# Low parts of the last layer's attention weights split between VectorE and GpSimd, with a new order of steps

## What was changed

For tiles 1 and 3 of the last layer the step `lp` is done by VectorE and no longer by GpSimd. The operation, its operands and its semaphores are the same. All plans have new times, and so a new order. The plan of one batch now ends at 253.6 where it ended at 263.6, and its first masks stand at 7.4 where they stood at 14.5. The distance between batches is 61.831 where it was 61.830. Shown are the plans of GpSimd and SyncE, the end of VectorE's, and the new step. The other plans have the same steps as before with new times.

```diff
 POOL_PLAN = """
...
-    189.459:ad:2:3 193.189:rs:3:0 195.070:rs:3:1 228.071:lp:3:0 230.291:lp:3:1 233.072:wl:3:0 236.080:lp:3:2
-    240.157:wl:3:1 241.254:lp:3:3 244.761:wl:3:2 245.505:wl:3:3 252.032:ad:3:0 256.495:ad:3:1 257.042:ad:3:2
-    259.361:ad:3:3
...
+    184.882:ad:2:3 185.761:rs:3:0 187.532:rs:3:1 219.521:lp:3:0 220.279:wl:3:0 227.104:lp:3:2 228.940:wl:3:1
+    231.916:wl:3:2 232.967:wl:3:3 246.709:ad:3:0 246.817:ad:3:1 252.607:ad:3:2 253.399:ad:3:3
 """
 SP_PLAN = """
-    0.000:la:0:0 18.478:lx:0:0 107.698:td:3:0 263.627:ou:3:0
+    0.000:la:0:0 9.682:lx:0:0 173.209:td:3:0 253.583:ou:3:0
 """
...
 DVE_PLAN = """
-    194.409:av:3:1 194.882:nm:3:0 195.070:nm:3:1 196.261:lo:4:0 200.260:lo:4:1 216.254:qq:3:0 222.480:qq:3:1
-    222.674:qq:3:2 225.382:iv:3:0 228.381:qq:3:3 229.964:iv:3:1 232.879:iv:3:2 239.068:iv:3:3 252.032:om:3:0
-    255.674:om:3:1 256.805:om:3:2 257.452:om:3:3
...
+    186.640:av:3:1 186.697:nm:3:0 189.188:nm:3:1 190.316:lo:4:0 193.043:lo:4:1 208.010:qq:3:0 211.745:qq:3:1
+    212.624:iv:3:0 212.801:qq:3:2 222.125:iv:3:1 223.978:qq:3:3 225.091:iv:3:2 227.582:lp:3:1 228.262:iv:3:3
+    234.931:lp:3:3 242.147:om:3:0 245.775:om:3:1 247.890:om:3:2 249.067:om:3:3
...
+                elif what == "lp":
+                    dve.wait_ge(pt_ready[s], 12 * n + 8 + t + 1)
+                    dve.tensor_tensor(pl[s][:, t, :], prob[s][:, t, :], edge[s][:, t, :].bitcast(F32),
+                                      ALU.subtract).then_inc(pl_ready[s], 1)
```

More of the change, by code:

```diff
@@ L19 @@
 GAT_OF_LAYER = {0: 0, 1: 1, 3: 2}
[L24 to L29, removed]
@@ L30 @@
-DVE_PREPARE = [(23.38, 'g0', 0), (25.70, 'g1', 0), (33.46, 'g3', 0)]
-POOL_PREPARE = [(36.50, 'lo3', 0), (44.93, 'cl', 0), (44.95, 'cl', 1), (44.97, 'cl', 2), (44.99, 'cl', 3)]
-PE_PLAN = """
[L33 to L41, removed]
+STARTS = [0.000, 61.831, 123.662, 185.493, 247.324, 309.155, 370.986, 432.817, 494.648, 556.479, 618.310,
+          680.141, 741.972, 803.803, 865.634, 927.465, 989.296, 1051.127, 1112.958, 1174.789, 1236.620,
+          1298.451, 1360.282, 1422.113, 1483.944, 1545.775, 1607.606, 1669.437, 1731.268, 1793.099,
+          1854.930, 1916.761]
@@ new lines @@
+PE_PREPARE = [(16.84, 'w1t', 0)]
+ACT_PREPARE = [(15.69, 'hi0', 0), (17.96, 'hi1', 0), (29.40, 'hi3', 0), (31.61, 'ch', 0), (31.63, 'ch', 1), (31.65, 'ch', 2), (31.67, 'ch', 3)]
+DVE_PREPARE = [(15.77, 'g0', 0), (18.95, 'g1', 0), (31.58, 'g3', 0)]
+POOL_PREPARE = [(31.60, 'lo3', 0), (37.62, 'cl', 0), (37.64, 'cl', 1), (37.66, 'cl', 2), (37.68, 'cl', 3)]
+PE_PLAN = """
+    15.218:tn:0:0 17.080:tn:0:1 19.213:vl:0:0 19.759:vl:0:1 20.672:vl:0:2 24.165:vl:0:3 25.979:ot:0:0
+    36.188:tr:0:0 37.891:tr:0:1 40.877:pd:0:0 45.215:tr:0:2 45.948:pd:0:1 47.358:tr:0:3 49.546:pd:0:2
+    52.624:pd:0:3 61.297:tn:1:0 64.553:tn:1:1 65.981:vl:1:0 67.637:vl:1:1 68.760:vl:1:2 69.859:vl:1:3
+    72.014:ot:1:0 75.998:tr:1:0 81.897:tr:1:1 86.467:pd:1:0 89.603:tr:1:2 93.953:pd:1:1 98.857:pd:1:2
+    98.967:tr:1:3 105.050:pd:1:3 113.089:tn:2:0 117.667:tn:2:1 121.674:wc:0:0 125.174:wc:0:1 126.935:wc:0:2
+    130.363:wc:0:3 135.189:ag:0:0 136.321:ag:0:1 138.286:ag:0:2 141.915:ag:0:3 146.020:tn:3:0 148.330:tn:3:1
+    149.460:wc:1:0 150.458:wc:1:1 154.548:wc:1:2 159.064:wc:1:3 161.461:ag:1:0 162.381:ag:1:1 169.355:ag:1:2
+    170.965:ag:1:3 187.376:tn:4:0 190.757:tn:4:1 194.635:vl:3:0 195.806:vl:3:1 197.703:vl:3:2 198.357:vl:3:3
+    201.166:ot:3:0 237.371:pd:3:0 241.307:pd:3:1 242.409:pd:3:2 248.108:pd:3:3
@@ L42 @@
 """
 ACT_PLAN = """
[L44 to L58, removed]
+    15.419:hi:0:0 18.614:hi:0:1 19.214:cp:0:0 21.748:wh:0:0 22.817:cp:0:1 23.402:cp:0:2 25.301:cp:0:3
@@ new lines @@
+    26.553:wh:0:1 29.668:wh:0:2 29.776:pr:0:0 29.944:wh:0:3 31.027:pr:0:1 31.629:ex:0:0 37.388:pr:0:2
+    37.492:tp:0:0 37.891:ex:0:1 39.199:pr:0:3 41.481:tp:0:1 41.608:ex:0:2 42.369:ro:0:0 45.215:tp:0:2
+    45.247:ex:0:3 46.416:ro:0:1 48.519:tp:0:3 49.920:ro:0:2 56.674:ro:0:3 63.681:hi:1:0 64.553:hi:1:1
+    66.383:cp:1:0 67.637:cp:1:1 70.460:wh:1:0 70.461:wh:1:1 71.875:cp:1:2 71.876:cp:1:3 71.993:wh:1:2
+    71.994:wh:1:3 73.023:pr:1:0 74.263:pr:1:1 74.474:ex:1:0 74.791:pr:1:2 75.846:pr:1:3 76.704:ex:1:1
@@ new lines @@
+    76.909:tp:1:0 84.792:tp:1:1 86.055:ex:1:2 92.619:tp:1:2 94.796:ex:1:3 101.742:tp:1:3 113.089:hi:2:0
+    122.987:hi:2:1 124.384:yh:0:0 125.701:yh:0:1 128.006:yh:0:2 133.315:yh:0:3 142.424:cn:0:0 143.852:ce:0:0
+    146.586:cn:0:1 147.251:ce:0:1 147.334:hi:3:0 149.669:hi:3:1 151.054:yh:1:0 153.818:yh:1:1 155.339:yh:1:2
+    159.065:yh:1:3 171.750:cn:1:0 173.286:ce:1:0 176.152:cn:1:1 176.153:ce:1:1 187.932:hi:4:0 193.028:hi:4:1
+    195.760:cp:3:0 196.992:cp:3:1 199.056:cp:3:2 199.557:cp:3:3 203.465:pr:3:0 204.544:pr:3:1 211.058:ex:3:0
@@ L59 @@
+    212.801:pr:3:2 213.618:hp:3:0 215.194:ex:3:1 218.906:sc:3:0 219.787:pr:3:3 220.279:wh:3:0 225.091:ex:3:2
+    225.539:hp:3:1 227.008:sc:3:1 227.131:hp:3:2 227.287:ex:3:3 228.940:wh:3:1 229.210:sc:3:2 231.229:wh:3:2
+    231.250:sc:3:3 232.929:hp:3:3 232.967:wh:3:3 239.704:on:3:0 241.236:ox:3:0 245.020:on:3:1 245.160:ox:3:1
+    246.890:on:3:2 247.890:ox:3:2 248.108:on:3:3 248.109:ox:3:3
 """
 DVE_PLAN = """
-    14.548:mk:0:0 15.441:mk:1:0 18.336:mk:2:0 18.478:st:0:0 18.479:av:0:0 18.480:st:0:1 20.265:av:0:1
@@ L62 @@
[L62 to L71, removed]
@@ L72 @@
-    183.106:uu:1:2 183.884:uu:1:3 185.240:cx:1:0 188.484:cx:1:1 189.802:st:3:0 190.333:av:3:0 193.891:st:3:1
-    194.409:av:3:1 194.882:nm:3:0 195.070:nm:3:1 196.261:lo:4:0 200.260:lo:4:1 216.254:qq:3:0 222.480:qq:3:1
-    222.674:qq:3:2 225.382:iv:3:0 228.381:qq:3:3 229.964:iv:3:1 232.879:iv:3:2 239.068:iv:3:3 252.032:om:3:0
-    255.674:om:3:1 256.805:om:3:2 257.452:om:3:3
+    7.432:mk:0:0 8.500:mk:1:0 10.539:mk:2:0 11.026:st:0:0 11.227:av:0:0 11.753:st:0:1 12.128:av:0:1
+    13.064:nm:0:0 15.766:nm:0:1 17.879:lo:0:0 18.896:lo:0:1 29.776:qq:0:0 34.694:qq:0:1 37.552:pl:0:0
@@ new lines @@
+    37.963:qq:0:2 40.691:iv:0:0 41.916:pl:0:1 42.196:qq:0:3 42.517:iv:0:1 42.805:iv:0:2 45.215:pl:0:2
+    48.355:iv:0:3 49.603:st:1:0 50.046:pl:0:3 50.796:av:1:0 57.530:nm:1:0 59.568:st:1:1 60.980:av:1:1
+    63.037:nm:1:1 63.681:lo:1:0 65.530:lo:1:1 73.023:qq:1:0 74.263:qq:1:1 81.150:pl:1:0 83.645:qq:1:2
+    86.952:pl:1:1 89.075:iv:1:0 90.164:xo:1:0 90.231:iv:1:1 91.423:qq:1:3 92.619:pl:1:2 94.649:xo:1:1
+    96.980:st:2:0 97.419:iv:1:2 98.241:av:2:0 100.340:xo:1:2 101.526:iv:1:3 102.501:pl:1:3 106.789:xo:1:3
@@ new lines @@
+    106.837:nm:2:0 109.300:st:2:1 111.004:av:2:1 115.095:lo:2:0 116.493:nm:2:1 122.987:lo:2:1 124.384:yl:0:0
+    128.163:yl:0:1 129.341:yl:0:2 133.315:yl:0:3 135.189:dg:0:0 135.498:uu:0:0 137.931:dg:0:1 139.989:uu:0:1
+    141.140:dg:0:2 141.677:uu:0:2 142.744:dg:0:3 143.169:uu:0:3 144.423:cx:0:0 148.113:cx:0:1 148.357:lo:3:0
+    150.458:lo:3:1 151.471:yl:1:0 153.818:yl:1:1 157.593:yl:1:2 159.993:yl:1:3 165.189:uu:1:0 167.589:uu:1:1
+    172.644:uu:1:2 175.521:uu:1:3 175.783:cx:1:0 179.065:cx:1:1 182.958:st:3:0 184.339:av:3:0 185.262:st:3:1
@@ L76 @@
+    186.640:av:3:1 186.697:nm:3:0 189.188:nm:3:1 190.316:lo:4:0 193.043:lo:4:1 208.010:qq:3:0 211.745:qq:3:1
+    212.624:iv:3:0 212.801:qq:3:2 222.125:iv:3:1 223.978:qq:3:3 225.091:iv:3:2 227.582:lp:3:1 228.262:iv:3:3
+    234.931:lp:3:3 242.147:om:3:0 245.775:om:3:1 247.890:om:3:2 249.067:om:3:3
 """
 POOL_PLAN = """
-    20.927:rs:0:0 21.873:rs:0:1 29.827:wl:0:0 36.455:wl:0:1 37.021:wl:0:2 37.729:wl:0:3 52.458:ad:0:0
-    59.491:ad:0:1 64.866:ad:0:2 65.691:rs:1:0 67.757:ad:0:3 72.328:rs:1:1 75.113:wl:1:0 76.409:wl:1:1
@@ L80 @@
-    89.827:wl:1:2 92.107:wl:1:3 107.319:rs:2:0 123.549:rs:2:1 186.100:ad:2:0 188.882:ad:2:1 189.000:ad:2:2
-    189.459:ad:2:3 193.189:rs:3:0 195.070:rs:3:1 228.071:lp:3:0 230.291:lp:3:1 233.072:wl:3:0 236.080:lp:3:2
-    240.157:wl:3:1 241.254:lp:3:3 244.761:wl:3:2 245.505:wl:3:3 252.032:ad:3:0 256.495:ad:3:1 257.042:ad:3:2
-    259.361:ad:3:3
+    11.401:rs:0:0 12.861:rs:0:1 29.959:wl:0:0 30.310:wl:0:1 34.948:wl:0:2 37.584:wl:0:3 46.376:ad:0:0
+    46.610:ad:0:1 56.401:rs:1:0 59.060:ad:0:2 59.398:ad:0:3 62.680:rs:1:1 71.067:wl:1:0 82.588:wl:1:1
@@ L84 @@
+    83.960:wl:1:2 91.581:wl:1:3 101.651:rs:2:0 116.733:rs:2:1 182.164:ad:2:0 182.900:ad:2:1 184.301:ad:2:2
+    184.882:ad:2:3 185.761:rs:3:0 187.532:rs:3:1 219.521:lp:3:0 220.279:wl:3:0 227.104:lp:3:2 228.940:wl:3:1
+    231.916:wl:3:2 232.967:wl:3:3 246.709:ad:3:0 246.817:ad:3:1 252.607:ad:3:2 253.399:ad:3:3
 """
 SP_PLAN = """
-    0.000:la:0:0 18.478:lx:0:0 107.698:td:3:0 263.627:ou:3:0
+    0.000:la:0:0 9.682:lx:0:0 173.209:td:3:0 253.583:ou:3:0
 """
```

## What the kernel has to compute

```python
def _L3_gnn_ref(x, adj, W, a):
    h = jnp.einsum('bnf,fo->bno', x, W)
    s1 = h @ a[:F_OUT, 0]
    s2 = h @ a[F_OUT:, 0]
    e = jax.nn.leaky_relu(s1[:, :, None] + s2[:, None, :], negative_slope=ALPHA)
    att = jnp.where(adj > 0, e, jnp.float32(NEG_BIG))
    att = jax.nn.softmax(att, axis=1)
    h_prime = jnp.einsum('bij,bjo->bio', att, h)
    return jax.nn.elu(h_prime)
...
h = jnp.maximum(_layernorm(x, axis=-1), 0.0)
x = x + _L3_gnn_ref(h, adj, L3_gnn_W, L3_gnn_a)
```

## Baseline

| What | Before |
|---|---|
| median time of 3 runs | 1866.23 us |
| the profiled execution's own time | 1865.69 us |
| its span in the trace | 1863.9 us |
| TensorE matmul (PE) busy | 1775.7 us, 95% |
| VectorE (DVE) busy | 1702.8 us, 91% |
| ScalarE (ACT) busy | 1543.2 us, 83% |
| GpSimd (POOL) busy | 1045.1 us, 56% |
| mean granted TensorE clock, share of full | 0.989 |

### Profiler output for the unedited kernel

The page is one execution under the profiler, slowest core; times in us unless marked ns, Lnnn a source line. Parts: engine busy times, 40 slices in busy tenths (PEclk is TensorE's granted clock), DMA queues, the critical chain, the costliest instruction groups (busy, mean ns, idle before and its releaser), DMA issues.

```text
span 1863.9 us, 39145 instructions
## 1 busy us (share of the span) xinstructions
PE 1775.7 (95%) x13188; PEld 1659.8 (89%) x13188; DVE 1702.8 (91%) x4800; ACT 1543.2 (83%) x3656; POOL 1045.1 (56%) x1425
## 2 busy tenths in 40 slices
PE   4889999999999999999999999999999999999984
PEld 3779999999999999999999998999999999999874
DVE  5789999999999999999999999999999999999873
ACT  4669888889888889988888988888988888988765
POOL 3335556665556665555666555666555665555545
PEclk9899999999999999999999999999999999999998
DMA  5000211211121211221120121121121111022000
GB/s 198 12 12 13 58 55 49 58 32 38 58 58 47 58 46 24 57 58 52 52 57 15 55 58 55 49 58 28 42 58 57 46 58 47 24 58 58 18 18 23
DMA packets 123141, 89.30 MB, mean 48 GB/s; under 512 B 71360, under 2 KB 106176, under 8 KB 122944
## 3 DMA queue, kind: packets, MB, share of 16 engines
q1 hardware_dynamic: 122944, 86.79, 16.4%
HBM read 53.22 MB, written 16.78 MB: 38 GB/s over the span
## 4 chain that ended last, share of the span: by engine, by line
ACT 31%; DVE 28%; PE 25%; POOL 6%; issue 5%; DMA 5%; SPq 0%; POOLq 0%; DVEq 0%; ACTq 0%
ACT prob L380 8%; DVE prob L480 7%; PE ps L549 7%; PE ps L551 6%; PE ps L550 6%; ACT prob L376 5%; DVE ht_lo L490 3%; ACT edge L373 2%; DMA out<-xs 2%; DVE prob L534 2%; ACT th L390 2%; DMA xs<-x 2%; ACT tp L390 2%; DVE prob L529 2%; POOL rstd L317 2%
## 5 line engine op out<-in xcount | busy, mean ns | idle before, releaser
L321 POOL TENSOR_TENSOR ht_lo<-h,ht_hi 128x256 fp32r<-128x256 f32 x384 | 343.9, 905 | 547.2 <-ACT ht_hi L363 543.2
L551 PE MATMUL ps<-ht_hi,pl 128*128 128x256 f32 x1536 | 433.3, 282 | 0.0
L380 ACT ACTIVATE prob<-prob,neg_max 128x512 f32<-128x512 f32 x384 | 285.0, 742 | 19.6 <-DVE neg_max L502 19.5
L502 DVE CUSTOM_DVE_ANT_0 prob<-prob,pen 128x512 f32<-128x512 f32 x384 | 276.7, 727 | 16.5 <-ACT prob L376 14.9
L551 PEld LDWEIGHTS ps<-ht_hi,pl 128*128 128x128 f32 x1536 | 291.5, 190 | 0.0
L376 ACT ACTIVATE prob<-ps,h 128x512 f32<-128x512 f32 x384 | 259.7, 695 | 3.4 <-PE ps L609 2.3
L480 DVE TENSOR_SCALAR prob<-xs,mean_var,rstd 128x256 f32<-128x256 f32 x512 | 252.6, 534 | 6.2 <-POOL rstd L317 4.0
L549 PE MATMUL ps<-wg_hi,ht_hi 128*128 128x258 f32 x768 | 232.2, 302 | 12.0 <-DVE ht_lo L490 10.7
L356 ACT ACTIVATE ht_hi<-ps 128x512 fp32r<-128x512 f32 x320 | 191.0, 597 | 38.5 <-PE ps L585 36.6
L585 PE MATMUL ps<-ident,prob 128*128 128x128 f32 x1280 | 191.1, 276 | 30.8 <-DVE prob L480 26.0
L550 PE MATMUL ps<-wg_lo,ht_hi 128*128 128x258 f32 x768 | 218.6, 285 | 0.0
(11 more groups left out here) (87 smaller groups left out, 5513.6 us busy)
## 6 DMA issues: line engine op xcount, KB each, us to landing
prob<-adj SPq DMA_DIRECT2D x32, 1024.0 KB, 5.2
xs<-x SPq DMA_DIRECT2D x32, 512.0 KB, 3.7
out<-xs SPq DMA_DIRECT2D x32, 512.0 KB, 3.9
pen<-pen SPq DMA_TRANSPOSE x128, 2.5
tprob<-L_gnn_a SPq DMA_DIRECT2D x2, 256.0 KB, 7.7
prob<-L_gnn_w_root SPq DMA_DIRECT2D x2, 256.0 KB, 8.1
prob<-L_gnn_w_rel SPq DMA_DIRECT2D x2, 256.0 KB, 7.4
tprob<-L_gnn_W SPq DMA_DIRECT2D x1, 256.0 KB, 4.0
```

Source lines behind the costliest of these rows:

```text
L321: pool.tensor_tensor(ht_lo[s][:, t, :], h[s][:, t, 0:D], ht_hi[s][:, t, 0:D].bitcast(F32), ALU.subtract).then_inc(whl_ready[s], 1)
L380: act.activation(prob[s][:, t, :], prob[s][:, t, :], ACT.Exp, scale=-1.0, bias=neg_max[s][:, t:t + 1], accum_out=row_sum[s][:, t:t + 1])\
L502: dve.tensor_tensor_reduce(prob[s][:, t, :], prob[s][:, t, :], penalties[s][:, t, :], -1.0, -LOWEST, ALU.add, ALU.min, neg_max[s][:, t:t + ...
L551: mm = pe.matmul(acc, ll, rh, start=False, stop=(j == len(pairs) - 1))
```

## Timing with the edit

The kernel now needs 1.4% more time.

The changed kernel takes 1892.47 us (median of 4 runs, 1891.11 to 1895.14), the kernel before 1865.63 us beside it. The ratio is 1.0145, with a 95% interval of 1.0127 to 1.0163: slower by 27 us.

The account below looks back on a forecast made before the run. The prediction took TensorE to bound the middle, with VectorE's lateness and a shorter batch about cancelling. About 2.5 us at the end and 1 to 2 us from the last batches' shorter plan gave 1866 - 4 = 1862 us, range 1850 to 1878.

Parts of the forecast that it names:

- The limit in the middle: Repeating part: TensorE, busy 614.07 of 620 us, sets the pace; at most about 1% can be won, however steps are ordered.
- The load moved to VectorE: 64 subtractions of 128x512 leave GpSimd; up to 51 us added to VectorE, about 609 of 620 us in the middle.
- VectorE's lateness: Middle of the run: VectorE nearly as full as TensorE, its lateness costing 0 to 5 us.
- a shorter way through a batch: Repeating batches: a shorter way through each gives back about as much as VectorE's lateness costs, 0 to 5 us.
- The forecast's strongest rival: VectorE, in-order at 98%, delivers late; TensorE idles a third of 51 us: 1880 us; slower by over 0.2% given 0.32.
- some of VectorE's operations to get shorter: Middle: some of VectorE's own operations shorten as GpSimd stands in their way less; no size given.
- The end of the run: Last batch: two of four low parts, 1.27 us each, leave GpSimd's queue, so the last products start about 2.5 us earlier.

Follow-up runs that it names:

- run 9179: Not a label: 9179 counts matmuls between 310 and 1546 us in the changed kernel with three `wl` subtractions ahead of the next batch's `rs` steps; 1874.52 us.

## Afterwards

### Why the prediction was wrong

The forecast was 1862 us with a range of 1850 to 1878; measured were 1892.47 us.

- **The limit in the middle.** The forecast read TensorE, busy 614.07 of 620 us, as what sets the pace, so that little could be won. That holds: none of the seven altered kernels that were run did more matmuls between 310 and 1546 us than the kernel before (9201).
- **The load moved to VectorE.** The two subtractions a batch that VectorE takes over from GpSimd were put at up to 51 us, 0.802 us a piece, and at about 609 of 620 us busy in the middle. Measured were 43.9 us, 0.686 us a piece, and 606.23 us. The size was right enough. (51 us are 0.027 of the span and not 0.026; the forecast's 17 us for the middle go by 0.027.)
- **The step that failed: "I expect TensorE's idle share to stay near 1%, with VectorE's lateness costing 0 to 5 us, and a shorter way through a batch giving about as much back."** TensorE's idle time between 310 and 1546 us went from 14.0 to 25.1 us, a batch from 55.18 to 55.84 us, and that stretch alone lost 15.4 us (9086 matmuls in place of 9201), where 0 to 5 had been allowed. No gain from a shorter way through a batch shows there. The new order was taken as neutral or a small gain. Alone, with the subtractions left on GpSimd, it took 1919.56 us, 54 us more than before. The split alone, in the old order, took 1916.94 us, 52 us more. Neither half's cost could be read off a busy share, and they don't add: together they cost 27 us, as the new order leaves GpSimd too little time for four low parts (TensorE then waits 0.81 us in each batch) and the split cures just that.
- **The main cause of the measured outcome** is a collision that the new order makes. It puts three GpSimd subtractions of 0.74 us right beside the pair of normalisations on VectorE for which TensorE's next transposes wait. The pair takes 1.47 us and not 0.73, and TensorE stands still 0.66 us in front of these transposes in the batch shown; over the middle its waits for normalised rows went from nothing to 16.1 us. With nothing altered but these three subtractions queued ahead of the two small steps in front of them (which hand VectorE the factors for these normalisations), the pair took 0.74 us, the batch 55.35 us, and the kernel 1874.52 us: 18 of the 27 us.
- **Most of the other 9 us is in the first 124 us**, where that kernel gets 527 matmuls done, the changed one 513 and the one before 565. The forecast had no term for the start. There the traces show the same collision once more: six operations of VectorE on the last layer's weights run beside four GpSimd subtractions of 128x512, take up to 1.37 us and not 0.43, and TensorE's second group of attention transposes starts 5 us later (38.42 and not 33.46 us). No run removed this one.
- **The forecast's strongest rival had the place and not the reason.** It said that VectorE at 98% would hand over normalised rows late, for 1880 us. Rows were late, but fullness was not why: in the run with the three subtractions moved VectorE was just as full (1207.68 of 1236 us, against 1207.22) and the rows were in time.
- **The forecast also expected some of VectorE's operations to get shorter**, with GpSimd less in the way. The mean normalisation went from 534 to 588 ns. GpSimd's total fell by 80 us, but what counts is when it runs.
- **The end of the run.** The last products were to start 2.5 us earlier, with two low parts out of GpSimd's queue. The first lines are the kernel before, the others the changed kernel's last batch:

```profile
1841.41 0.63 ACT L373 ACTIVATE edge<-prob 128x512 fp32r<-128x512 f32 x1
...
1850.71 0.56 PE L549 MATMUL ps<-ht_hi,edge 128*128 128x256 f32 x1 [11.92 <-POOL ht_lo L321]
```

```profile
1866.89 0.62 ACT L372 ACTIVATE edge<-prob 128x512 fp32r<-128x512 f32 x1
...
1873.79 0.61 ACT L372 ACTIVATE edge<-prob 128x512 fp32r<-128x512 f32 x1
...
1874.44 0.69 DVE L541 TENSOR_TENSOR pl<-prob,edge 128x512 fp32r<-128x512 f32 x1 [1.91 <-ACT edge L372]
1874.79 0.92 POOL L320 TENSOR_TENSOR ht_lo<-h,ht_hi 128x256 fp32r<-128x256 f32 x1 [0.45 <-ACT ht_hi L369]
...
1875.86 0.55 PE L552 MATMUL ps<-ht_hi,edge 128*128 128x256 f32 x1 [11.86 <-POOL ht_lo L320]
```

From ScalarE's first rounded tile to the first of these products it was 9.3 us before (1841.41 to 1850.71) and is 9.0 us now (1866.89 to 1875.86). GpSimd's queue was indeed shortened, but ScalarE now spreads its four roundings over 6.9 us where it took 5.7, and both VectorE and GpSimd wait for it. The gain was 0.3 us: behind the queue that was relieved stood another one.

### What to carry to other kernels

When a change comes with a new order of steps on several in-order queues, the order is a change of its own and may outweigh the named one. Price it by asking, for each step that the busiest engine waits for, what now runs beside its producer; a GpSimd step that stands in its queue behind a small one is freed just when that small one has also released VectorE, as the three subtractions were here. And test the halves one by one before crediting either: here the order alone cost 54 us, the split alone 52, and both together 27.

### What the runs showed of the hardware

- Beside GpSimd's subtractions of 128x256 a pair of VectorE normalisations of 128x256 took 1.47 us; with GpSimd idle, in the kernel with the three subtractions moved, it took 0.74 us. The excess of 0.73 us is the length of one such subtraction (0.74 us). The Trainium skill, in "SBUF — State Buffer", section "Who interferes with whom", describes this as a lock and not a shared rate. It was not varied here which engine starts first.
- A small operation is held nearly as long as a large one takes: beside GpSimd's subtractions of 128x512 (1.37 us each) a VectorE cast of 128x4 took 1.10 us, and 0.17 us in the kernel before, where GpSimd was idle.
- The same subtraction of 128x512 with both operands in the same memory took 1.354 us on GpSimd and 0.686 us on VectorE, 0.51 of it.
- VectorE at 97.7% busy (1207.68 of 1236 us, the subtractions moved earlier) let TensorE run 9179 matmuls in the middle; at 95.0% (1174.45 us, the split alone in the old order) it ran 8908.
